# Layer 1's edge one-hots in the expert stage: compared with numbers kept in PSUM, the column one-hots kept in PSUM in pieces of seven columns

## The chip, the core and the metric

One core of a Trainium2 chip runs the whole program. The time is the device time of one execution in microseconds (us), from the median of several runs. A profile of one execution gives the spans, waits and durations of every instruction on TensorE (PE, with its weight loads PEld), VectorE (DVE), ScalarE (ACT), GpSimd (POOL) and the queue of SyncE (SP).

## What is computed

The reference is a model of two layers over 3125 nodes of width 256. Each layer is a graph part and a feed-forward part, each added to its input after a layer norm:

```python
x = x + _L0_gnn_ref(_layernorm(x), edge_index, edge_weight, ...)   # 53125 edges, 4 heads
x = x + _L0_ffn_ref(_layernorm(x)[None], ...)[0]                   # 16 experts, 2 per node, 256 -> 512 -> 256
x = x + _L1_gnn_ref(_layernorm(x), ..., src, dst, edge_type_200)   # relations, scatter-add over dst
x = x + _L1_ffn_ref(_layernorm(x)[None], ...)[0]                   # chosen half of the nodes, 256 -> 1024 -> 256
```

Layer 0's feed-forward part (the expert stage) is the one that matters here:

```python
probs = jax.nn.softmax(logits, axis=-1)
top_probs, top_idx = jax.lax.top_k(probs, 2)
hidden = jax.nn.silu(x @ w1[e]) * (x @ w2[e])
expert_out = hidden @ w3[e]
```

Layer 1's graph part needs its 53125 edges in the order of their target rows. That order is made on the chip, and for layer 1 it is made while the expert stage runs.

## The kernel before

**The expert stage.** The nodes are grouped by expert into 64 tiles of 128 rows (MT = 64). The stage is a pipeline written out step by step, each engine with its own program of the steps s. For a tile t, SP loads the three weight blocks of its expert (512 KB each, line 1675, three tiles of buffers). POOL gathers the tile's 128 rows by an indirect DMA (line 1688, into `xs`, four tiles of buffers) and, at the end, scatters the tile's result rows (line 1697). PE turns the rows (line 1777), multiplies them with w1 and w2 (line 1789, 32 matmuls) and the hidden rows with w3 (line 1799, 8 matmuls). ACT copies the turned rows (line 1752), takes the Silu of the w1 product (the gate, line 1758) and copies the result out (line 1765). DVE multiplies the gate with the w2 product in PSUM (the hidden product, line 1718). In step s PE does the w1 and w2 products of tile s and then the w3 product of tile s-1, so a hidden product has about one tile's time before PE asks for it.

**The sort of layer 1's edges beside it.** The edges lie in 17 blocks of 25 columns on 125 partitions. Every third step, from step 7 on, DVE works on one block. `select` (lines 630 to 645, one step earlier) gives each edge its place. `mark` (lines 666, 671, 675) makes one-hots of it: `rows1`, a compare of the edge's row with the numbers 0 to 108 (125 x 2725), `cols1`, a compare of its column with the numbers 0 to 31 (125 x 800), and `moved1`, the product of `cols1` with the edge's four value planes (125 x 3200). The number row `iota` and all three results lie in SBUF. PE then places the block with 25 matmuls two steps later (line 685), DVE keeps the result a step after that (lines 701 and 702, before the next `mark`), and POOL sends it out with four indirect DMAs (line 712), two in each of two steps. In POOL's program of a step stand the gather, the scatter of results, and then the two DMAs of records, if there are any.

In `mark`, a `link` behind an instruction makes DVE wait until it has ended; the compare of rows has none, so the next instruction may start behind it at once. The profile's names go by memory, not by the kernel's views: `acc` in the expert stage is scratch in SBUF that holds `rows1`, `cols1` and `moved1`, `zero` is gate and hidden rows, `sort_ps` is the PSUM tile of which bank 2 (`psPut`) takes the placed block, `sort_oh` the turned rows, `ln_xn` the gathered rows, `hot_run` and `XN` hold weights, `ln_xT` the result rows, `records` the sorted edges.

Of the kernel before, what the change touches and what calls it, by code (L numbers as in the profile page):

```python
# [16 lines left out]
ALU = mybir.AluOpType  # L17
# [3 lines left out]
P = 128  # L21
# [5 lines left out]
class Chain:  # L27
# [10 lines left out]
    def link(self, ins):  # L38
        ins.then_inc(self.sem, 1)
        self.n += 1  # L40
        self.eng.wait_ge(self.sem, self.value())
# [9 lines left out]
def build(nc, a, out):  # L51
# [4 lines left out]
    EP = next(p for p in range(P, 0, -1) if E % p == 0)  # L56
    EC = E // EP
    H, _, O = a["L0_gnn_Ws"].shape
    R = a["L1_gnn_rel_emb"].shape[0]
    NE, _, FH = a["L0_ffn_w1"].shape  # L60
    FF = a["L1_ffn_w1"].shape[1]
    KD = D // P
# [23 lines left out]
    def sb(name, shape, dt=F32, c=ctx):  # L86
        return c.enter_context(nc.sbuf_tensor(name, shape, dt))
# [6 lines left out]
    def sem(name):  # L94
        phase_sems.append(nc.alloc_semaphore(name=name))
        return phase_sems[-1]
# [18 lines left out]
    iota = sb("iota", [P, R])  # L115
# [77 lines left out]
    class Dense:  # L193
# [5 lines left out]
        def __init__(self, tag, c, width):  # L199
            self.width, self.leaving = width, None  # L200
            self.pipeline, self.locate, self.back = by_tiles
            self.xn = sb(tag + "_xn", [P, CH, D], c=c)
            self.xT = sb(tag + "_xT", [P, CH, KD, P], c=c)
            self.psT = ps(tag + "_psT", [P, 2, 512], c)
            self.psF = ps(tag + "_psF", [P, 2, 512], c)
            self.spread, self.std, self.normed, self.turned, self.copied, self.product, self.used = (
                sem(tag + "_" + n) for n in ("spread", "std", "normed", "turned", "copied", "product", "used"))
# [189 lines left out]
    CB = 25  # L397
# [4 lines left out]
    COLS = 4 * CK  # L402
    ROWS = -(-(EP * CB + NT * 2 * (CK - 1)) // COLS)
# [31 lines left out]
    def span(flat, at, n, *shape):  # L435

        names = " ".join("abcd"[:len(shape)])
        return flat[0:shape[0] if n is None else n, at:at + int(np.prod(shape))]\
            .rearrange(f"p ({names}) -> p {names}", **dict(zip("abcd", shape)))

    class EdgeSort:
# [5 lines left out]
        def __init__(self, l, hot, run, field, tot):  # L447
            self.l, self.tpu, self.nf = l, TPUS[l], FIELDS[l]
            self.hot, self.run = (m[0:EP, :].rearrange("p (k b c) -> p k b c", k=NBLK, b=NB) for m in (hot, run))
            self.flat_hot, self.flat_run = hot, run  # L450
            self.field, self.tot, self.planes = field, tot, None
            self.kept_numbers = None

        def keep_places(self, c):
# [203 lines left out]
        def mark(self, dve, link, k, rows, cols, moved):  # L658

            v = nc.vector  # L660
            at = slice(k * CB, (k + 1) * CB)
            bufs = rows.shape[1]
            if k >= bufs:
                dve.wait_ge(self.put, k - bufs + 1)
            full = [EP, CB, ROWS]
            v.tensor_tensor(rows[:, k % bufs, :, :], self.pos[:, 1, at].unsqueeze(2).to_broadcast(full),
                            iota[0:EP, 0:ROWS].unsqueeze(1).to_broadcast(full), ALU.is_equal)
            full = [EP, CB, COLS]
            if k >= 1:
                dve.wait_ge(self.marked, k)  # L670
            link(v.tensor_tensor(cols[:, :, :], self.pos[:, 2, at].unsqueeze(2).to_broadcast(full),
                                 iota[0:EP, 0:COLS].unsqueeze(1).to_broadcast(full), ALU.is_equal))
            source = self.field if self.planes is None else self.planes
            full = [EP, CB, source.shape[2], COLS]
            v.tensor_tensor(moved[:, k % bufs, :, :, :], cols[:, :, :].unsqueeze(2).to_broadcast(full),  # L675
                            source[:, at, :].unsqueeze(3).to_broadcast(full), ALU.mult).then_inc(self.marked, 1)

        def place(self, pe, k, rows, moved, psum):

            pe.wait_ge(self.marked, k + 1)  # L680
            if k >= 1:
                pe.wait_ge(self.kept, k)
            bufs, width = rows.shape[1], moved.shape[3] * COLS
            for c in range(CB):
                ins = pe.matmul(psum[0:ROWS, 0:width], rows[:, k % bufs, c, :],  # L685
                                moved[:, k % bufs, c, :, :].rearrange("p f c -> p (f c)"),
                                start=(c == 0), stop=(c == CB - 1))
            ins.then_inc(self.put, 1)
# [95 lines left out]
        def keep_units(self, dve, psum):  # L784
# [9 lines left out]
    es1 = EdgeSort(1, flat_hot, flat_run, sb("field1", [EP, EC, FIELDS[1]], c=c1),  # L794
                   sb("tot1", [EP, NBLK, NB], BF16, c=c1))
    keyb1 = sb("keyb1", [EP, EC], BF16, c=c1)

    with ExitStack() as c:
# [15 lines left out]
        moved = work[0:EP, 2 * CB * ROWS:].rearrange("p (k c f j) -> p k c f j", k=2, c=CB, f=FIELDS[0])  # L814
        cols = sb("cols", [EP, CB, COLS], c=c)
# [420 lines left out]
    with ExitStack() as c2:  # L1236
# [138 lines left out]
        with ExitStack() as c:  # L1375
# [33 lines left out]
            shifted, exped, moved = sem("shifted"), sem("exped"), sem("moved")  # L1409
# [202 lines left out]
            with ExitStack() as cc:  # L1612
# [6 lines left out]
                at = WD * FH // P * D  # L1619
# [7 lines left out]
                nrows, ncols = CB * ROWS, CB * COLS  # L1627
                half = spent[:, :].bitcast(BF16)
                rows1 = span(half, 0, EP, 1, CB, ROWS)
                cols1 = span(half, nrows, EP, CB, COLS)  # L1630
                moved1 = span(half, nrows + ncols, EP, CB * 4 * COLS).rearrange(
                    "p (k c f j) -> p k c f j", k=1, c=CB, f=4)
                at_planes = nrows + nrows % 2 + 5 * ncols
# [17 lines left out]
                psX, psH1, psH2 = dn.psT[:, 0, :], dn.psF, psE[:, 0:2, :]  # L1651
                psY = srt.psum, dn.psT[:, 1, :]
                psPut = psE[:, 2, :]
                banks1 = [dn.psF[:, 0, :], dn.psF[:, 1, :], psPut]

                mark_at = {7 + 3 * k: k for k in range(NBLK)}
# [7 lines left out]
                with nc.Block() as block:  # L1664
# [42 lines left out]
                    @block.vector  # L1707
                    def _(dve):
                        v = nc.vector
                        link = Chain(dve, chain).link  # L1710

                        for s in range(MT + 1):
                            if s < MT:
                                dve.wait_ge(S["gated"], s + 1)
                                dve.wait_ge(S["h2"], s + 1)
                                if s >= 2:
                                    dve.wait_ge(S["y"], s - 1)
                                v.tensor_tensor(hid[:, s % 2, :], gate[:, s % 2, :], psH2[:, s % 2, :], ALU.mult)\  # L1718
                                    .then_inc(S["hidden"], 1)
                            if s == 2:  # L1720
                                es1.starts(link, spent, counts[:, 0, :], counts[:, 1, :])
                            if s == 3:
                                es1.units(link, spent)
                            if s == 4:
                                es1.chunks(link, spent)
                            if s == 5:
                                es1.unit_starts(link, spent)
                            if s == 6:
                                es1.keep_units(dve, psPut)
                                es1.split(link, numi1, planes1)  # L1730
                            if s in keep_at:
                                if keep_at[s] == 0:
                                    dve.wait_ge(cleared, 1)
                                es1.keep_planes(dve, keep_at[s], psPut, ordered1)
                            if s in select_at:
                                es1.select(link, select_at[s], 1, chosen1, chosen1[:, 1, :, :])
                            if s in mark_at:
                                k = mark_at[s]
                                es1.mark(dve, link, k, rows1, cols1, moved1)
                        es1.number_rows(dve, link, lines1, rowi1, rowb1)  # L1740
                        es1.unpack(dve, link, banks1, seg[1][:, :], other[1][:, :],
                                   (etype1[:, :],))
# [69 lines left out]
    with ExitStack() as c4:  # L1812
# [3 lines left out]
        with ExitStack() as c:  # L1816
            wl = sb("wl", [P, KD, 2 * D], c=c)
            with ExitStack() as cc:
# [16 lines left out]
                moved = sem("norm_moved")  # L1835
# [622 lines left out]
```

## Time and profile before

| | |
|---|---|
| median of 3 runs | 2415.15 us (2413.93 to 2418.41) |
| the profiled execution | 2413.54 us, of which 2411.8 us span |
| busy share of the span | PE 73%, DVE 75%, POOL 59%, ACT 28% |
| mean granted TensorE clock | 0.785 |

The difference of 1.7 us between the profiled execution's time and its span lies ahead of the first and behind the last instruction. The busy shares are means over all stages of the program; a stage has to be read by itself.

### The profile page before, as it was taken

Reading aid. Unit: us, or ns where it says so; the run is one execution under the profiler, and the core shown is the slowest. Engines: PE = TensorE matmul, PEld = TensorE weight load, DVE = VectorE, ACT = ScalarE, POOL = GpSimd, SP = SyncE. Lnnn points to the kernel's source line nnn. Section 1 sums busy time; section 2 is a strip of 40 time slices with the busy share of each in tenths; the row PEclk is TensorE's granted clock in tenths of the full one; section 3 lists DMA queues with packets and bytes.
Section 4 is the critical chain, followed back from the end, with each engine's and each line's share of the span. In section 5 each row is a group of like instructions: output and inputs, shape, how many; then the busy total and the mean of one; then the engine's idle time right before and its main releaser. Section 6 shows DMA issues by size and latency. Waiting matters only on the chain. (4 is left out here: it accounts for less than half of the span.)

```text
span 2411.8 us, 40334 instructions
## 1 busy us (share of the span) xinstructions
PE 1757.8 (73%) x9823; PEld 1305.5 (54%) x9823; DVE 1814.4 (75%) x4733; ACT 675.3 (28%) x1960; POOL 1424.7 (59%) x1204
## 2 busy tenths in 40 slices
PE   0799677786777754798988966566676677668997
PEld 0799444454444433688888854334343344336776
DVE  8998798888989877576666527677777777765395
ACT  0000100000000012111111116565555566535231
POOL 0588577777777720368888830677777777710300
PEclk9955777767666655899999986677778877678999
DMA  3011454544444431788888972577777777731101
GB/s 104 2 3 4 110 177 131 132 131 129 124 121 123 127 61 38 236 288 259 265 255 272 266 228 90 174 201 205 206 203 203 205 204 204 191 51 38 28 0 53
DMA packets 212784, 352.18 MB, mean 146 GB/s; under 512 B 49312, under 2 KB 122460, under 8 KB 212572
## 3 DMA queue, kind: packets, MB, share of 16 engines
q0 software_dynamic: 74656, 168.91, 27.9%
q1 hardware_dynamic: 138044, 182.21, 24.5%
q8 instruction: 45, 0.74, 0.1%
q14 instruction: 39, 0.32, 0.0%
HBM read 324.66 MB, written 26.36 MB: 146 GB/s over the span
## 5 line engine op out<-in xcount | busy, mean ns | idle before, releaser
L1069 POOL DMA_INDIRECT e_rows<-table,e_gidx x904 | 898.4, 994 | 277.0 <-issue 257.8
L1308 PE MATMUL e_psO<-e_rows,e_oh 128*128 128x260 f32 x880 | 361.2, 570 | 38.8 <-DVE acc L1134 34.8
L1134 DVE TENSOR_TENSOR acc<-acc,e_psO 128x260 f32 (+1 forms) x672 | 331.7, 494 | 37.0 <-PE e_psO L1308 5.4
L1308 PEld LDWEIGHTS e_psO<-e_rows,e_oh 128*128 128x128 f32 x880 | 219.5, 272 | 124.2 <-DVE acc L1134 74.0
L1209 PE MATMUL e_psA<-e_own_of_unit,e_ohT 128*128 (+2 forms) x904 | 107.7, 178 | 236.3 <-DVE e_ohT L1107 121.6
L2130 PE MATMUL e_psO<-e_rows,e_oh 128*128 128x456 bf16 x464 | 213.2, 459 | 85.9 <-DVE e_oh L2090 85.9
L1209 PEld LDWEIGHTS e_psA<-e_own_of_unit,e_ohT 128*128 128x128 bf16 x904 | 80.4, 99 | 341.4 <-issue 331.5
L712 POOL DMA_INDIRECT records<-ordered,s_chunk x68 | 151.5, 2228 | 100.7 <-DVE s_chunk L610 69.1
L685 PE MATMUL sort_ps<-work 125*109 125x64 f32 x850 | 154.6, 381 | 40.7 <-DVE work L675 35.5
L2030 ACT ACTIVATE away<-iota_b,etype 128x200 bf16<-128x200 bf16 x464 | 176.0, 450 | 4.1 <-issue 0.7
L1688 POOL DMA_INDIRECT ln_xn<-token_rows,slot_row x64 | 108.9, 1702 | 113.4 <-POOLq L102 92.7
L685 PEld LDWEIGHTS sort_ps<-work 125*109 125x109 f32 x850 | 152.1, 295 | 43.8 <-DVE work L675 37.1
L1718 DVE TENSOR_TENSOR zero<-zero,sort_ps 128x512 f32<-128x512 f32 x64 | 43.8, 686 | 169.6 <-PE sort_ps L1789 113.1
L1296 ACT ACTIVATE e_psA<-e_sc 128x16 f32<-128x16 f32 x110 | 20.6, 187 | 537.7 <-DVE e_sc L1287 537.7
L2132 PE MATMUL e_psO<-e_rows,e_oh 128*128 128x256 bf16 x464 | 159.8, 344 | 0.0
L2131 PE MATMUL e_psO<-e_rows,e_oh 128*128 128x256 bf16 x464 | 158.7, 342 | 0.0
L1697 POOL DMA_INDIRECT chosen_rows<-ln_xT,slot_row x64 | 104.4, 1631 | 73.2 <-ACT ln_xT L1765 58.6
L2090 DVE TENSOR_SCALAR e_oh<-iota_b,seg,inverse 128x128 bf16<-128x128 bf16 x464 | 114.5, 322 | 29.3 <-DVE inverse L2085 29.0
L1304 DVE TENSOR_TENSOR e_rows<-e_rows,e_psA 128x1024 f32<-128x1024 f32 x110 | 133.1, 1210 | 0.0
L1789 PE MATMUL ln_psF<-sort_oh,hot_run 128*128 128x128 f32 x1024 | 131.5, 284 | 1.1 <-ACT sort_oh L1752 0.7
L712 POOL DMA_INDIRECT records<-XN,s_chunk x68 | 117.3, 1725 | 20.7 <-issue 20.7
L1789 PEld LDWEIGHTS ln_psF<-sort_oh,hot_run 128*128 128x128 f32 x1024 | 125.8, 200 | 2.1 <-issue 1.1
(386 smaller groups left out, 3661.2 us busy)
## 6 DMA issues: line engine op xcount, KB each, us to landing
hot_run<-in_L_ffn_w_dram SPq DMA_DIRECT2D x107, 512.0 KB, 5.8
XN<-in_L_ffn_w_dram SPq DMA_DIRECT2D x85, 512.0 KB, 4.4
e_edge_row<-edge_rows SPq DMA_DIRECT2D x116, 256.0 KB
e_rows<-table,e_gidx POOLq DMA_INDIRECT x904
e_edge_row<-edge_rows SPq DMA_DIRECT2D x110, 128.0 KB
table<-frow SPq DMA_DIRECT2D x25, 192.5 KB, 2.2
table<-frow SPq DMA_DIRECT2D x25, 130.0 KB, 1.9
token_rows<-ln_xn SPq DMA_DIRECT2D x25, 128.0 KB, 1.7
```

What stands on the lines that cost most here:

```text
L685: ins = pe.matmul(psum[0:ROWS, 0:width], rows[:, k % bufs, c, :], moved[:, k % bufs, c, :, :].rearrange("p f c -> p (f c)"), start=(c == 0 ...
L712: pool.indirect_dma_start(out=rec_d[self.l][k % n], out_offset=bass.IndirectOffsetOnAxis(ap=self.chunk[0:SROWS, k, j:j + 1], axis=0), in_= ...
L1069: pool.indirect_dma_start(out=rows[:, r, t, 0:width], out_offset=None, in_=table, in_offset=bass.IndirectOffsetOnAxis(ap=gidx[:, r, t:t + ...
L1134: v.tensor_tensor(d, d, psO[:, units * (r % (4 // units)) + j, 0:accw], ALU.add).then_inc(S["added"], 1)
L1209: ins = pe.matmul(out, ohT[:, r % 2, t, :], seen[:, :, bass.ds(g * units + t // tpu, 1)] .rearrange("p k a -> p (k a)"), start=True, stop= ...
L1304: v.tensor_tensor(f, f, spread(psA, r).unsqueeze(3).to_broadcast([P, TPG, H, O]), ALU.mult)\
L1308: return pe.matmul(out[:, 0:A0], oh[:, r, t, :], rows[:, r, t, :], start=start, stop=stop)
L1789: ins = pe.matmul(p_[:, s % 2, m * P:(m + 1) * P], w[r][:, j, m * P:(m + 1) * P], xsT[:, s % 2, j, :], start=(j == 0), stop=(j == KD - 1))
L2030: ins = nc.scalar.activation(away[:, t, :], iota_b[:, :], ACT.Abs, scale=-1.0, bias=etype1[:, bass.ds(g * TPG + t, 1)])
L2130: pe.matmul(out[:, 0:A1], lhs, row[:, 2 + 2 * D:T1 + R], start=start, stop=False)
L2131: pe.matmul(out[:, 0:D], lhs, row[:, 2:2 + D], start=False, stop=False)
L2132: return pe.matmul(out[:, 0:D], lhs, row[:, 2 + D:2 + 2 * D], start=False, stop=stop)
```

## The change

The numbers 0 to 127 are copied once, in step 6, into columns 128 to 255 of PSUM bank 2 (`number1`). In layer 1's `mark`, both compares take the numbers from there. `cols1` moves to columns 256 to 479 of the same bank, in 4-byte elements where it was bf16, with room for seven of a block's 25 columns; the new `mark_parts` makes the column one-hots and their products in four pieces of 7, 7, 7 and 4 columns, each instruction linked to the next. `rows1` and `moved1` stay in SBUF as before. Layer 0's sort, which runs the same `mark`, keeps its form. No wait on another engine is added or removed.

```diff
             full = [EP, CB, ROWS]
+            number = iota if self.number is None else self.number
             v.tensor_tensor(rows[:, k % bufs, :, :], self.pos[:, 1, at].unsqueeze(2).to_broadcast(full),
-                            iota[0:EP, 0:ROWS].unsqueeze(1).to_broadcast(full), ALU.is_equal)
+                            number[0:EP, 0:ROWS].unsqueeze(1).to_broadcast(full), ALU.is_equal)
+            if self.number is not None:
+                self.mark_parts(link, k, cols, moved, number)
+                return
...
+        def mark_parts(self, link, k, cols, moved, number):
+
+            v = nc.vector
+            half = cols.shape[1]
+            for lo in range(0, CB, half):
+                n = min(half, CB - lo)
+                at = slice(k * CB + lo, k * CB + lo + n)
+                full = [EP, n, COLS]
+                link(v.tensor_tensor(cols[:, 0:n, :], self.pos[:, 2, at].unsqueeze(2).to_broadcast(full),
+                                     number[0:EP, 0:COLS].unsqueeze(1).to_broadcast(full), ALU.is_equal))
+                full = [EP, n, self.planes.shape[2], COLS]
+                ins = v.tensor_tensor(moved[:, 0, lo:lo + n, :, :], cols[:, 0:n, :].unsqueeze(2).to_broadcast(full),
+                                      self.planes[:, at, :].unsqueeze(3).to_broadcast(full), ALU.mult)
+                if lo + n < CB:
+                    link(ins)
+            ins.then_inc(self.marked, 1)
...
-                cols1 = span(half, nrows, EP, CB, COLS)
...
+                number1 = psPut[:, 4 * COLS:4 * COLS + P]
+                cols1 = psPut[0:EP, 2 * P:2 * P + 7 * COLS].rearrange("p (c j) -> p c j", j=COLS)
...
                                 es1.split(link, numi1, planes1)
+                                link(v.tensor_copy(number1, iota[:, 0:P]))
+                                es1.number = number1
```

The DVE's program of one `mark` in the expert stage, from the hidden product ahead of it to those behind it, before the change (a row is line, operation, what it writes and reads by the profile's names, partitions x elements):

```order
L1718 TENSOR_TENSOR zero<-zero,sort_ps 128x512
L666 TENSOR_TENSOR acc<-s_pos,iota 125x2725
L671 TENSOR_TENSOR acc<-s_pos,iota 125x800
L675 TENSOR_TENSOR acc<-acc 125x3200
L1718 TENSOR_TENSOR zero<-zero,sort_ps 128x512 x2
```

All three instructions of the `mark` read their two inputs from SBUF (`s_pos`, `iota` and `acc` lie there). The same place of the DVE's program with the change (line numbers behind the edit have moved by up to 23):

```order
L1741 TENSOR_TENSOR zero<-zero,sort_ps 128x512
L667 TENSOR_TENSOR acc<-s_pos,sort_ps 125x2725
L690 TENSOR_TENSOR sort_ps<-s_pos,sort_ps 125x224
L693 TENSOR_TENSOR acc<-sort_ps,acc 125x896
L690 TENSOR_TENSOR sort_ps<-s_pos,sort_ps 125x224
L693 TENSOR_TENSOR acc<-sort_ps,acc 125x896
L690 TENSOR_TENSOR sort_ps<-s_pos,sort_ps 125x224
L693 TENSOR_TENSOR acc<-sort_ps,acc 125x896
L690 TENSOR_TENSOR sort_ps<-s_pos,sort_ps 125x128
L693 TENSOR_TENSOR acc<-sort_ps,acc 125x512
L1741 TENSOR_TENSOR zero<-zero,sort_ps 128x512 x2
```

Between the same two hidden products stand nine instructions instead of three, over the same number of elements, each with one input in PSUM and one in SBUF; four of them write PSUM.

## Rows read from the trace of the kernel before

**Rows 1.** The page: 40 slices of the span, 60.3 us each, busy tenths.
```profile
POOL 0588577777777720368888830677777777710300
```

**Rows 2.** Stretches of the expert stage, from start to end in us.
```profile
core 0: us, PE busy (x) PEld busy (x) DVE busy (x) ACT busy (x) POOL busy (x), PEclk, DMA share, GB/s
1042.00:1366.00 324.00, 289.81 (x2337) 273.18 (x2337) 214.10 (x236) 61.07 (x138) 271.73 (x150) 0.97 0.86 263
1366.00:1415.00 49.00, 46.40 (x362) 43.44 (x361) 13.25 (x15) 10.18 (x24) 33.88 (x24) 1.00 0.94 283
1360.00:1400.00 40.00, 38.08 (x313) 35.70 (x312) 16.55 (x21) 7.98 (x18) 32.99 (x24) 1.00 0.98 295
```

**Rows 3.** Lines 1688, 1697, 712 from 1042 to 1366: ns min/median/max, idle before.
```profile
L1688 POOL DMA_INDIRECT ln_xn<-token_rows,slot_row x45: 972/1020/4732, 1042.4 to 1361.5; - x45
...
  issue: 13.4, 44
...
L1697 POOL DMA_INDIRECT chosen_rows<-ln_xT,slot_row x46: 986/1007/4724, 1041.0 to 1362.8; - x46
...
L712 POOL DMA_INDIRECT records<-XN,s_chunk x59: 1470/1522/5104, 1059.7 to 1364.5; - x59
```

**Rows 4.** Timeline around one mark: start us, us, engine, line.
```profile
1350.58 2.99 DVE L666 TENSOR_TENSOR acc<-s_pos,iota 125x2725 bf16<-125x2725 int32 x1
...
1351.93 3.40 POOL L1697 DMA_INDIRECT chosen_rows<-ln_xT,slot_row  x1 [0.81 <-ACT ln_xT L1765]
...
1353.48 0.99 DVE L671 TENSOR_TENSOR acc<-s_pos,iota 125x800 bf16<-125x800 int32 x1
1354.50 3.49 DVE L675 TENSOR_TENSOR acc<-acc 125x3200 bf16<-125x3200 bf16 x1
...
1355.63 3.76 POOL L712 DMA_INDIRECT records<-XN,s_chunk  x1 [0.30 <-issue]
...
1357.91 0.68 DVE L1718 TENSOR_TENSOR zero<-zero,sort_ps 128x512 f32<-128x512 f32 x1
...
1360.58 1.89 PE L1799 MATMUL ln_psT<-XN,zero 128*128 128x256 f32 x8
```

**Rows 5.** What PE waited for from 1042 to 1415: us, times, longest.
```profile
PE ln_psT L1777 <- DMA ln_xn<-token_rows,slot_row: 33.8, 18, 3.4
PE sort_ps L1799 <- DVE zero L1718: 2.1, 1, 2.1
```

**Rows 6.** The gate: line 1758 to 1367 and in all, then three in a row.
```profile
L1758 ACT ACTIVATE zero<-ln_psF x47: 597/597/598, 1042.4 to 1366.0; 128x512 f32<-128x512 f32 x47
...
L1758 ACT ACTIVATE zero<-ln_psF x64: 597/597/598, 987.4 to 1414.9; 128x512 f32<-128x512 f32 x64
...
1098.48 0.60 ACT L1758 ACTIVATE zero<-ln_psF 128x512 f32<-128x512 f32 x1 [1.35 <-PE ln_psF L1789]
1104.00 0.60 ACT L1758 ACTIVATE zero<-ln_psF 128x512 f32<-128x512 f32 x1 [1.35 <-PE ln_psF L1789]
1111.00 0.60 ACT L1758 ACTIVATE zero<-ln_psF 128x512 f32<-128x512 f32 x1 [1.40 <-PE ln_psF L1789]
```

**Rows 7.** DVE groups by line and form: busy us, mean ns.
```profile
L1304 DVE TENSOR_TENSOR e_rows<-e_rows,e_psA 128x1024 f32<-128x1024 f32 x110 | 133.1, 1210 | 0.0
...
L675 DVE TENSOR_TENSOR acc<-acc 125x3200 bf16<-125x3200 bf16 x17 | 59.4, 3495 | 0.6
...
L666 DVE TENSOR_TENSOR acc<-s_pos,iota 125x2725 bf16<-125x2725 int32 x17 | 50.8, 2990 | 0.0
...
L671 DVE TENSOR_TENSOR acc<-s_pos,iota 125x800 bf16<-125x800 int32 x17 | 16.8, 986 | 0.0
...
L640 DVE TENSOR_TENSOR chosen<-chosen 125x650 f32<-125x650 f32 x17 | 14.2, 836 | 0.6
```

**Rows 8.** Timeline in layer 0's graph stage, DVE and POOL.
```profile
504.05 1.21 DVE L1304 TENSOR_TENSOR e_rows<-e_rows,e_psA 128x1024 f32<-128x1024 f32 x1
504.14 0.95 POOL L1069 DMA_INDIRECT e_rows<-table,e_gidx  x1 [0.30 <-issue]
```

More of the change, by code:

```diff
@@ L450, in __init__ @@
             self.flat_hot, self.flat_run = hot, run
-            self.field, self.tot, self.planes = field, tot, None
+            self.field, self.tot, self.planes, self.number = field, tot, None, None
             self.kept_numbers = None
@@ L1653, in build @@
                 psPut = psE[:, 2, :]
+                number1 = psPut[:, 4 * COLS:4 * COLS + P]
+                cols1 = psPut[0:EP, 2 * P:2 * P + 7 * COLS].rearrange("p (c j) -> p c j", j=COLS)
+                assert ROWS <= P and 4 * COLS <= P
                 banks1 = [dn.psF[:, 0, :], dn.psF[:, 1, :], psPut]
```

## The prediction

> **What bounds the kernel now.** I read the page's slices first, then the busy times by stretch, then the instructions of POOL, PE's waits, and one `mark` in order of time. The whole program lasts 2411.8 us in the trace, and the change touches only the expert stage, about 980 to 1430. There POOL's slices, the 17th to the 24th, stand at 8 of ten for most of the stage [rows 1], though POOL does no arithmetic in it: it only issues indirect DMAs. From 1042 to 1366, the time in which the marks run, POOL is busy 271.7 us with 150 of them [rows 2]. Between two lie 0.30 us (13.4 us over 44) [rows 3], so 45 us more: 317 of 324 us. POOL is full. It is full because some of its instructions are long: their medians are 1.02, 1.01 and 1.52 us, their longest 4.7 to 5.1 us. At the medians the 150 would take 45 x 1.02 + 46 x 1.01 + 59 x 1.52 = 182 us; 90 us are stretch [rows 3].
>
> One `mark` shows where the stretch comes from [rows 4]. A POOL DMA starts at 1351.93 under the row compare (1350.58 to 1353.57), and ends at 1355.33, which is 0.86 us after the column compare ended at 1354.47. The next starts at 1355.63 under the product, which ends at 1357.99, and ends 1.40 us after that. Each sits until DVE leaves a gap and then does about its usual work. These three DVE instructions read two operands from SBUF.
>
> PE, which would otherwise set the pace, waits 33.8 us for gathered rows, 18 times, and 2.1 us for a hidden product [rows 5]. Two gates in a row stand 5.52 us apart when PE does not wait, and 7.00 when a block is placed between [rows 6]; so three tiles need 18.04 us of PE, 6.01 each. Measured are 323.6 us for 46 tiles [rows 6], 7.03 each. With 16 placements among the 46 the floor is 46 x 5.52 + 16 x 1.48 = 277.6; 46.0 us are lost. They are accounted for: the waits of 33.8 (a little of it behind 1366) and 2.1, and 0.03 x 324 = 9.7 for a granted clock of 0.97, where behind 1366 it is 1.00 [rows 2], come to 45.6.
>
> **What the change removes.** Row compare, column compare and product each keep one SBUF input, the other comes from PSUM. Does POOL run beside such an instruction? Line 1304 reads SBUF and PSUM, 1.21 us, and the indirect DMA issued 0.09 us into it takes 0.95 us, the usual [rows 8]. So the marks should no longer hold POOL. What still does is `select`, three compares of about 0.84 us [rows 7], at most 2.5 us per three tiles. POOL's three tiles are then 3 x (1.02 + 1.01 + 0.60) + 4 x (1.52 + 0.30) = 15.2 us [rows 3], at most 17.7 with the whole of `select`, under PE's 18.04. Gathers run ahead again by up to three tiles and PE's waits for them go.
>
> The Trainium skill, "SBUF — State Buffer", section "Who interferes with whom", says that VectorE's second SBUF input shares a read interface with GpSimd, but also, marked as inferred, that a tensor_tensor does not stall descriptor generation, since that needs the write interface. By the second sentence the marks would not be what stretches POOL, and the time would stay near 2415; it is a rival below. The stretches that end with the compares [rows 4] speak against it.
>
> **What the change adds.** From the 2725 and 800 elements in 2.990 and 0.986 us [rows 7] a DVE compare costs 1.041 ns an element and 0.153 us besides; the product of 3200 in 3.495 costs 0.16 besides. A PSUM input does not change this: line 1304's 1024 elements would be 1.219 us by it, and take 1.210. The nine new instructions are 2.99 + (0.83 + 4 x 0.153) + (3.33 + 4 x 0.16) = 8.40; with some 0.03 us at each of eight links (as between 1354.47 and 1354.50 [rows 4]) about 8.6 us, where the `mark` took 7.41 (1350.58 to 1357.99). So 1.2 us more per mark, 20 us of DVE in all. Nothing in this trace writes PSUM from DVE, nor reads and writes one bank in one instruction. Nothing excludes that the 800 elements in four pieces are slower; a gain there is excluded, since DVE needs a clock for each element. The nearest rows are line 1304's (no extra); the other end is half the rate, +0.83 us per mark. I take no extra, as line 1304 shows a PSUM operand at full rate.
>
> What hides the 1.2 us: behind the `mark` on DVE stands the next hidden product (1357.91 to 1358.59), and PE asks for it at 1360.58 [rows 4]. That is 2.0 us of slack; 0.8 remains, and at half rate for the column pieces none. The block's placement comes a tile later still. The one place without cover is the first mark, where PE already waits the 2.1 us [rows 5]: +1.2 there, and 0.29 us (128 x 1.041 + 0.153) for the copy of the numbers in the step ahead. Together 1.5 us. The gap on DVE is otherwise idle time: 214 of 324 us are busy [rows 2], 233 will be.
>
> **What bounds next.** The DMA engines. Their share is 0.86 over 324 us [rows 2], or 279 us for 46 tiles: 6.06 us of full use a tile, as much as PE's 6.01. They are not used in full: the shares where POOL's backlog is being worked off are 0.94 and 0.98 [rows 2]. At 0.96 a tile takes 6.31 us, 46 take 290.3, and 33.3 are saved. At 1.0, or with PE as the bound, 46 tiles cost about 278 to 279, plus DVE's 2.1 that stays: some 43. At 0.94 it is 6.45 a tile and 27. From the 47th gate to the last of the 64, 1366.0 to 1414.9 [rows 6], eight tiles take 48.9 us where PE needs 45.6 with one placement; half of these 3.3 come back, 1.5. The sum: 33.3 + 1.5 - 1.5 = 33.3 us, from the profiled 2413.5 to **2380**. That execution lies 1.6 us under the median of the runs; I let the number stand.
>
> **The rivals.**
> 1. *DMA binds harder* (0.15). Once gathers are prompt, weights and gathers compete all the time, and weights come late: PE's waits change from rows to weights. For it: behind 1366, at a share of 0.94, a tile still takes 48.9 / 8 = 6.1 us with one placement among eight, where PE needs 5.7, though POOL is still catching up there. Against it: no wait of PE for weights is among the rows of now [rows 5]. At 6.7 us a tile 308 us, 15 saved: 2398.
> 2. *DVE becomes the bound* (0.05), the case that ends slower. If DVE ran at half rate with a PSUM operand, all of a mark's 6725 elements would cost 7.0 us more, 15.6 in all. Of the 8.2 us added 2.0 are covered, and PE waits 6.2 at each of 17 marks: +105 - 33, or 2485. It decides the sign where a mark exceeds 7.4 + 2.0 (slack) + 2.0 (33 over 17), 11.4 us. Line 1304's rate speaks against it; that it is only read, not written, PSUM leaves it open.
> 3. *POOL stays held* (0.03). If the new instructions hold POOL as the old ones do, the lock lasts 1.2 us longer at each mark with POOL full: +20, 2434. Rows 8 speak against it.
> 4. *The stretch has another cause* (0.03): POOL stays as it is and DVE's extra is covered but for 1.5: 2415. The ends of the stretches [rows 4] speak against it.
>
> The forecast, 2368 to 2390, has 0.74.
>
> **How the numbers follow.** A measurement of this kernel can tell about 0.2%, 5 us, from no change. The likeliest case has its own range from PE's floor (43 + 3.3 - 1.5 = 45 saved, 2368) to a DMA share of 0.94 with a little of DVE's uncovered (27 + 0.5 - 4 = 23 saved, 2390). For 8 in 10 the first rival has to be in: 2368 to 2399. Faster has the forecast and the first rival, 0.89; slower the second and third, 0.08; same the fourth, 0.03.
>
> **What would show it.** POOL's instructions at 1.0 and 1.5 us beside the marks, with at most 2 us where they meet `select`; POOL waiting for result copies (line 1697 for ACT) through the stage where it now waits for nothing; PE's wait for gathered rows near zero; gates 5.5 and 7.0 us apart, 6.0 to 6.4 a tile; DMA share 0.94 or more; marks of 8.6 us. It would be wrong if marks take over 9.4 us and PE waits for hidden products, if PE's waits turn to weights, or if POOL's long instructions stay.

## The result and the profile after

The changed kernel takes 2374.0 us (median of 8 runs, 2370.49 to 2379.04) against 2417.95 (8 runs) of the kernel before: a ratio of 0.9819, 95% interval 0.9803 to 0.9835, or 44 us less. Forecast were 2380, and 2368 to 2399. The profiled execution took 2373.1 us, 2371.4 of it span. The page, POOL's slices, to set beside [rows 1]:

```profile
span 2371.4 us, 40437 instructions
...
POOL 0488577777777740137676600777777777700300
```

In the expert stage POOL stands at 6 and 7 where it stood at 8. The stretches of the stage after, as in [rows 2]:

```profile
core 0: us, PE busy (x) PEld busy (x) DVE busy (x) ACT busy (x) POOL busy (x), PEclk, DMA share, GB/s
1042.00:1326.00 284.00, 280.57 (x2339) 267.67 (x2338) 229.50 (x331) 59.64 (x138) 190.68 (x152) 0.99 0.95 300
```

PE is busy 280.6 of 284 us, and behind the first mark its gates stand 5.52, 5.52 and 7.00 us apart almost throughout, as where it waits for nothing: it has become the bound. POOL issues 152 DMAs in 191 us, 12.5 for ten of them where [rows 2] has 18.1. The gate, as in [rows 6], and what PE waited for from 1042 to 1380, as in [rows 5]:

```profile
L1783 ACT ACTIVATE zero<-ln_psF x47: 597/597/598, 1043.3 to 1326.9; 128x512 f32<-128x512 f32 x47
```

```profile
PE sort_ps L1824 <- DVE zero L1741: 3.3, 1, 3.3
PE ln_psF L1814 <- ACT sort_oh L1777: 2.7, 3, 1.2
```

The same 46 tiles take 283.5 us where they took 323.6. The 33.8 us of waits for gathered rows are gone from the list. The wait for the first mark's hidden product has grown from 2.1 to 3.3. POOL's three kinds of DMA from 1029 to 1327, ns minimum, median, maximum, as in [rows 3]:

```profile
L1711 POOL DMA_INDIRECT ln_xn<-token_rows,slot_row x48: 970/1008/1041, 1030.6 to 1324.8; - x48
...
L1720 POOL DMA_INDIRECT chosen_rows<-ln_xT,slot_row x49: 984/1002/1577, 1029.2 to 1326.1; - x49
...
L733 POOL DMA_INDIRECT records<-XN,s_chunk x60: 1470/1522/2145, 1061.0 to 1322.3; - x60
```

The medians are those of before; the maxima of 4.7 to 5.1 us have become 1.0 to 2.1. One mark in order of time, DVE, POOL and the first PE instruction that waits for the hidden product behind it, as in [rows 4]:

```profile
1075.52 0.69 DVE L1741 TENSOR_TENSOR zero<-zero,sort_ps 128x512 f32<-128x512 f32 x1 [2.17 <-PE sort_ps L1814]
...
1076.39 2.98 DVE L667 TENSOR_TENSOR acc<-s_pos,sort_ps 125x2725 bf16<-125x2725 int32 x1
1077.74 0.99 POOL L1720 DMA_INDIRECT chosen_rows<-ln_xT,slot_row  x1 [2.64 <-ACT ln_xT L1790]
1079.03 1.52 POOL L733 DMA_INDIRECT records<-XN,s_chunk  x1 [0.31 <-issue]
1079.29 0.39 DVE L690 TENSOR_TENSOR sort_ps<-s_pos,sort_ps 125x224 f32<-125x224 int32 x1
1079.71 1.09 DVE L693 TENSOR_TENSOR acc<-sort_ps,acc 125x896 bf16<-125x896 f32 x1
...
1080.86 1.48 POOL L733 DMA_INDIRECT records<-XN,s_chunk  x1 [0.30 <-issue]
...
1082.65 1.01 POOL L1711 DMA_INDIRECT ln_xn<-token_rows,slot_row  x1 [0.30 <-issue]
...
1083.96 1.00 POOL L1720 DMA_INDIRECT chosen_rows<-ln_xT,slot_row  x1 [0.30 <-issue]
...
1084.29 0.69 DVE L693 TENSOR_TENSOR acc<-sort_ps,acc 125x512 bf16<-125x512 f32 x1
1084.89 0.68 DVE L1741 TENSOR_TENSOR zero<-zero,sort_ps 128x512 f32<-128x512 f32 x1
...
1086.19 1.89 PE L1824 MATMUL sort_ps<-XN,zero 128*128 128x256 f32 x8
```

Five DMAs run beside one mark, each in its usual time; before, two were in it and both were held. The mark lasts from 1076.39 to 1084.98, 8.59 us. The hidden product ends at 1085.57 and PE asks for it at 1086.19: 0.6 us are left. The new forms on DVE (busy us, mean ns), as in [rows 7]:

```profile
L693 DVE TENSOR_TENSOR acc<-sort_ps,acc 125x896 bf16<-125x896 f32 x51 | 55.8, 1093 | 1.7
L667 DVE TENSOR_TENSOR acc<-s_pos,sort_ps 125x2725 bf16<-125x2725 int32 x17 | 50.7, 2985 | 0.0
...
L690 DVE TENSOR_TENSOR sort_ps<-s_pos,sort_ps 125x224 f32<-125x224 int32 x51 | 20.1, 394 | 1.2
```

The row compare takes 2.985 us with its numbers in PSUM and took 2.990 in SBUF. In these forms neither reading nor writing PSUM shows a cost on DVE.

### The profile page after: what moved, and what is told of

The parts are those of the page before. It is cut to its first block and busy times, and to the rows that moved or that the text cites. A ratio compares the mean times of both kernels' runs of the same rounds, so it can differ in the third digit from the quotient of the medians.

```text
span 2371.4 us, 40437 instructions
## 1 busy us (share of the span) xinstructions
PE 1738.7 (73%) x9823; PEld 1288.9 (54%) x9823; DVE 1830.1 (77%) x4836; ACT 673.6 (28%) x1960; POOL 1330.6 (56%) x1204
## 5 line engine op out<-in xcount | busy, mean ns | idle before, releaser
L1329 PE MATMUL e_psO<-e_rows,e_oh 128*128 128x260 f32 x880 | 356.4, 562 | 40.4 <-DVE acc L1155 36.0
L2155 PE MATMUL e_psO<-e_rows,e_oh 128*128 128x456 bf16 x464 | 221.3, 477 | 87.5 <-DVE e_oh L2115 87.5
L1329 PEld LDWEIGHTS e_psO<-e_rows,e_oh 128*128 128x128 f32 x880 | 214.6, 268 | 127.4 <-DVE acc L1155 78.6
L706 PE MATMUL sort_ps<-work 125*109 125x64 f32 x850 | 147.2, 368 | 47.8 <-DVE work L679 44.2
L706 PEld LDWEIGHTS sort_ps<-work 125*109 125x109 f32 x850 | 144.7, 283 | 50.9 <-DVE work L679 45.9
L2157 PE MATMUL e_psO<-e_rows,e_oh 128*128 128x256 bf16 x464 | 164.0, 353 | 0.0
L2156 PE MATMUL e_psO<-e_rows,e_oh 128*128 128x256 bf16 x464 | 163.6, 353 | 0.0
L1720 POOL DMA_INDIRECT chosen_rows<-ln_xT,slot_row x64 | 65.1, 1018 | 126.3 <-ACT ln_xT L1790 116.5
L1711 POOL DMA_INDIRECT ln_xn<-token_rows,slot_row x64 | 63.7, 996 | 113.4 <-POOLq L102 92.7
L733 POOL DMA_INDIRECT records<-XN,s_chunk x68 | 110.7, 1628 | 21.0 <-issue 21.0
```

Of the source, the lines that this page charges most:

```text
L733: pool.indirect_dma_start(out=rec_d[self.l][k % n], out_offset=bass.IndirectOffsetOnAxis(ap=self.chunk[0:SROWS, k, j:j + 1], axis=0), in_= ...
L1329: return pe.matmul(out[:, 0:A0], oh[:, r, t, :], rows[:, r, t, :], start=start, stop=stop)
L2155: pe.matmul(out[:, 0:A1], lhs, row[:, 2 + 2 * D:T1 + R], start=start, stop=False)
L2156: pe.matmul(out[:, 0:D], lhs, row[:, 2:2 + D], start=False, stop=False)
L2157: return pe.matmul(out[:, 0:D], lhs, row[:, 2 + D:2 + 2 * D], start=False, stop=stop)
```

## The experiments

The theory on record: each DVE instruction with two SBUF operands holds POOL's indirect DMAs, one with an operand in PSUM does not, so POOL falls under PE's 18.04 us per three tiles. The strongest rival that the prediction had not named: the pieces alone, with their gaps, do it. Ratios are to the kernel before, run on the same chip.

### Which part of the change does it

**Numbers alone.** Both compares from PSUM, the columns whole in SBUF as before:

```diff
-            if self.number is not None:
-                self.mark_parts(link, k, cols, moved, number)
-                return
...
-                                 iota[0:EP, 0:COLS].unsqueeze(1).to_broadcast(full), ALU.is_equal))
+                                 number[0:EP, 0:COLS].unsqueeze(1).to_broadcast(full), ALU.is_equal))
...
-                cols1 = psPut[0:EP, 2 * P:2 * P + 7 * COLS].rearrange("p (c j) -> p c j", j=COLS)
+                cols1 = span(half, nrows, EP, CB, COLS)
```

> Both compares take their numbers from PSUM, but the column one-hots stay in SBUF, whole, and the product of 3200 elements reads two SBUF operands as before. Theory (each VectorE instruction with two SBUF operands holds GpSimd's DMAs while it runs, one with an operand in PSUM does not): only the 3.5 us of the product hold, of 7.4 per mark; about three quarters of it, as before, lengthen GpSimd's work: 15.2 + 0.5 (select) + 2.6 = 18.3 us per three tiles against TensorE's 18.04, so nearly the whole gain: 2374 to 2386 us. Rival (the pieces with their gaps are what lets GpSimd in, not PSUM): no pieces here, so as before, 2410 to 2420.

2377.1 us, ratio 0.9823 (0.9797 to 0.9849). The theory's range holds it: as far as the interval tells, the whole gain, without pieces. Its stretch:

```profile
1042.00:1326.00 284.00, 278.68 (x2300) 264.77 (x2299) 216.29 (x234) 59.45 (x138) 220.71 (x149) 0.99 0.95 298
```

POOL needs 14.8 us for ten DMAs, more than with the whole change, since the product still holds it (17 of its DMAs start under a product, the longest takes 4.60 us), and that does not matter: PE is the bound.

**Pieces alone.** Everything in SBUF, columns in the four linked pieces:

```diff
-                                link(v.tensor_copy(number1, iota[:, 0:P]))
-                                es1.number = number1
+                                es1.number = iota
...
-                cols1 = psPut[0:EP, 2 * P:2 * P + 7 * COLS].rearrange("p (c j) -> p c j", j=COLS)
+                cols1 = span(half, nrows, EP, 7, COLS)
```

> The column one-hots and products in pieces of seven columns as in the change, but numbers and one-hots in SBUF, so each instruction reads two SBUF operands. Theory: each still holds GpSimd, but only until the next gap, at most 1.1 us; the row compare holds 3.0. Part of the gain: GpSimd at 19 to 20 us per three tiles, 2390 to 2405 us. Rival one (the gaps are all of it): as the change, 2370 to 2378. Rival two (GpSimd does not get in at such short gaps): a hold of 8.6 us where it was 7.4, 2420 to 2440.

2371.5 us, ratio 0.9800 (0.9771 to 0.9829): the first rival's number, and the theory's range was missed. PSUM is not needed, if DVE leaves gaps that POOL can use. Its stretch, two of its DVE forms, and the DMA that starts under a row compare:

```profile
1042.00:1326.00 284.00, 280.04 (x2334) 267.08 (x2334) 229.65 (x330) 59.77 (x139) 217.32 (x151) 0.99 0.97 300
```

```profile
L693 DVE TENSOR_TENSOR acc<-acc 125x896 bf16<-125x896 bf16 x51 | 55.8, 1095 | 1.8
...
L690 DVE TENSOR_TENSOR acc<-s_pos,iota 125x224 bf16<-125x224 int32 x51 | 20.4, 401 | 1.2
```

```profile
1113.07 2.99 DVE L667 TENSOR_TENSOR acc<-s_pos,iota 125x2725 bf16<-125x2725 int32 x1
1114.42 2.80 POOL L1719 DMA_INDIRECT chosen_rows<-ln_xT,slot_row  x1 [0.83 <-ACT ln_xT L1788]
```

The holds are still there, this DMA takes 2.80 us; only their price was set too high. POOL is at 14.4 us for ten, where the theory had 16 to 17 (its 19 to 20 less the 3.0 between DMAs). DVE's instructions take what they take from PSUM (1.095 against 1.093 us): DVE is not held in its turn.

**Rows alone.** The kernel before with one operand of one instruction elsewhere, so nothing but the place of the row compare's numbers (and the one copy that puts them there):

```diff
             v.tensor_tensor(rows[:, k % bufs, :, :], self.pos[:, 1, at].unsqueeze(2).to_broadcast(full),
-                            iota[0:EP, 0:ROWS].unsqueeze(1).to_broadcast(full), ALU.is_equal)
+                            number[0:EP, 0:ROWS].unsqueeze(1).to_broadcast(full), ALU.is_equal)
```

> Only the row compare takes its numbers from PSUM; the column compare and the product are as before the change, in SBUF and whole. Theory (GpSimd's three tiles cost 15.2 us and what the holds add; in the run with both numbers in PSUM the 3.5 us product added 2.4): a little more than there, 18.0 to 18.6 against TensorE's 18.04, 2376 to 2386 us. Rival (the holds count by their whole length, 4.5 us of 7.4): half of the gain, 2390 to 2400.

2376.0 us, ratio 0.9826 (0.9795 to 0.9857). That is the lower end of the theory's range, and far from the rival's. Its stretch, and one mark:

```profile
1042.00:1326.00 284.00, 281.12 (x2351) 267.98 (x2351) 216.18 (x237) 60.27 (x140) 226.21 (x151) 1.00 0.96 301
```

```profile
1128.57 2.98 DVE L667 TENSOR_TENSOR acc<-s_pos,sort_ps 125x2725 bf16<-125x2725 int32 x1
1129.92 0.98 POOL L1717 DMA_INDIRECT chosen_rows<-ln_xT,slot_row  x1 [0.67 <-ACT ln_xT L1787]
1131.21 1.52 POOL L730 DMA_INDIRECT records<-XN,s_chunk  x1 [0.30 <-issue]
1131.47 0.98 DVE L672 TENSOR_TENSOR acc<-s_pos,iota 125x800 bf16<-125x800 int32 x1
1132.49 3.49 DVE L676 TENSOR_TENSOR acc<-acc 125x3200 bf16<-125x3200 bf16 x1
1133.03 4.30 POOL L730 DMA_INDIRECT records<-XN,s_chunk  x1 [0.30 <-issue]
```

This is the plainest evidence that the place of the second operand holds POOL: the same instruction at the same length (2.985 against 2.990 us), the same gaps, and POOL's ten DMAs fall from 18.1 to 15.0 us. From 1030 to 1366, 39 of its DMAs start under a row compare and the longest takes 1.56 us, where before 15 of 16 were held, for up to 5.1; the product, which still reads two operands from SBUF, holds the records for 4.30 us in the same mark.

### How a hold ends

**A link alone**, behind the row compare of the kernel before:

```diff
-            v.tensor_tensor(rows[:, k % bufs, :, :], ...
+            ins = v.tensor_tensor(rows[:, k % bufs, :, :], ...
+            if self.planes is not None:
+                link(ins)
```

> The kernel before with nothing but a link behind layer 1's row compare, so that a gap stands between it and the column compare. Theory (held until the next gap): the row compare's 27 us and the product's 38 us of stretch stay, against 90 in all before: 19.3 us per three tiles, 6.45 a tile where it was 7.03: 2385 to 2398 us. Rival (a gap of some 0.03 us is too short to matter): 2412 to 2422.

2415.1 us, ratio 0.9994 (0.9975 to 1.0013): no change. The theory's number was missed, and the rival's was met, but not for the rival's reason:

```profile
1042.00:1326.00 284.00, 257.16 (x2037) 242.92 (x2036) 187.55 (x205) 53.46 (x121) 236.24 (x129) 0.95 0.85 261
```

```profile
1096.59 2.99 DVE L666 TENSOR_TENSOR acc<-s_pos,iota 125x2725 bf16<-125x2725 int32 x1
1097.00 3.46 POOL L1699 DMA_INDIRECT chosen_rows<-ln_xT,slot_row  x1 [0.30 <-issue]
1099.62 0.99 DVE L673 TENSOR_TENSOR acc<-s_pos,iota 125x800 bf16<-125x800 int32 x1
1100.64 3.49 DVE L677 TENSOR_TENSOR acc<-acc 125x3200 bf16<-125x3200 bf16 x1
1100.76 4.22 POOL L1690 DMA_INDIRECT ln_xn<-token_rows,slot_row  x1 [0.30 <-issue]
```

The gap at 1099.6 does let the DMA in: it ends at 1100.46, 0.88 us later, under the column compare. But the next DMA comes 0.30 us behind it, at 1100.76, just under the product, and is held to the product's end. Before, the first one was let in behind the column compare and ran under the product, and the next was held for the rest of it. One DMA goes in per gap either way; the time that POOL works within a mark is the same. I had counted which runs hold, and left out that the next DMA is held in its turn.

**The product cut in two as well**, all in SBUF:

```diff
-            v.tensor_tensor(moved[:, k % bufs, :, :, :], cols[:, :, :].unsqueeze(2).to_broadcast(full), ...
+            cuts = [0, CB] if self.planes is None else [0, 13, CB]
+            for lo, hi in zip(cuts, cuts[1:]):
+                ...
+                if hi < CB:
+                    link(ins)
```

> The kernel before, all in SBUF, with a link behind layer 1's row compare and the product in two linked halves: five gaps a mark in place of two, the longest run without a gap 3.0 us instead of 4.0. Theory (a held DMA goes in at the next gap on VectorE, so only the run it falls into counts): the row compare adds about 27 us over the stage and the rest 12 to 18, GpSimd at 17.8 to 18.3 us per three tiles: 2370 to 2382 us, with nothing in PSUM. Rival (PSUM or many small pieces are needed): 2400 to 2418.

2402.6 us, ratio 0.9927 (0.9903 to 0.9951). The theory missed here too, by 20 us, and the rival's range holds it, at its lower end: some 40% of the gain for one more gap that a DMA can use.

```profile
1042.00:1326.00 284.00, 264.87 (x2116) 250.50 (x2116) 199.61 (x229) 55.35 (x127) 228.13 (x136) 0.96 0.88 273
```

Put together, from these stretches (and the same one of the kernel before: 237.81 us for 131 DMAs), with 0.30 us between two DMAs [rows 3]; the last column is from the first and the last gate between 1060 and 1326:

| kernel | POOL, ten DMAs + 3.0 us | measured us per three tiles |
|---|---|---|
| before | 18.2 + 3.0 = 21.2 | 21.1 |
| a link alone | 18.3 + 3.0 = 21.3 | 21.2 |
| link and product in two | 16.8 + 3.0 = 19.8 | 20.1 |
| rows alone | 15.0 + 3.0 = 18.0 | 18.2 |
| numbers alone | 14.8 + 3.0 = 17.8 | 18.2 |
| pieces alone | 14.4 + 3.0 = 17.4 | 18.1 |
| the change | 12.5 + 3.0 = 15.5 | 18.1 |

Above 18.04 us the stage follows POOL; below it follows PE, and what POOL is spared further buys nothing.

### What bounds beside POOL

**DVE: pieces of two columns**, to use up the cover.

```diff
-                cols1 = psPut[0:EP, 2 * P:2 * P + 7 * COLS].rearrange("p (c j) -> p c j", j=COLS)
+                cols1 = psPut[0:EP, 2 * P:2 * P + 2 * COLS].rearrange("p (c j) -> p c j", j=COLS)
```

> The change with pieces of two columns: 26 instructions in place of 8, a mark of about 12.1 us by 0.153 us and 0.03 us of link for each. GpSimd is not held. Theory (2.0 us of cover over a mark of 7.4 us, as the prediction has it): TensorE waits 2.7 us for a hidden product at each of 17 marks, 46 us: 2415 to 2425 us. Rival (VectorE's work has more cover than that, since only one tile in three has a mark): 2372 to 2385.

2436.9 us, ratio 1.0076 (1.0049 to 1.0103): slower than the kernel before, and by 12 us more than expected. Its stretch, its waits, and one mark:

```profile
1042.00:1326.00 284.00, 242.68 (x1910) 227.79 (x1909) 227.25 (x506) 48.84 (x114) 149.95 (x125) 0.95 0.80 248
```

```profile
PE sort_ps L1824 <- DVE zero L1741: 26.4, 8, 6.8
PE ln_psT L1824 <- DVE zero L1741: 23.3, 9, 2.8
```

```profile
1088.53 2.98 DVE L667 TENSOR_TENSOR acc<-s_pos,sort_ps 125x2725 bf16<-125x2725 int32 x1
...
1100.56 1.27 DVE L1741 TENSOR_TENSOR zero<-zero,sort_ps 128x512 f32<-128x512 f32 x2
...
1101.29 2.83 PE L1824 MATMUL sort_ps<-XN,zero 128*128 128x256 f32 x8 [2.80 <-DVE zero L1741]
```

The mark lasts 12.1 us and PE waits at 17 places, 49.7 us in all, 6.8 at the first and about 2.7 at each of the others: the cover of 2.0 us holds. What was left out is the clock: granted 0.95 over the stretch, and behind this wait the eight matmuls take 2.83 us where they take 1.89 [rows 4]; 0.04 of 284 us against the change's 0.99 is 11 us. These waits of PE cost more than their own length.

**DMA: half of w3's matmuls left out.**

```diff
-                                for m in range(FH // P):
+                                for m in range(FH // P // 2):
```

> The change with half of the matmuls with w3 left out (so half of each expert's output; all weights are still loaded): TensorE's floor falls from 18.04 to 15.2 us per three tiles. It measures what bounds next. Theory of the prediction (a DMA share times time is a fixed amount of work, 5.84 to 6.06 us a tile): the stage keeps its length within 6 us, 2368 to 2378. Rival (the share stretches and shrinks with the load, there is room in the DMA engines): gates 5.3 to 5.7 us apart and 15 to 30 us less.

2352.0 us (one run), 22 less than the change: the time is the rival's, the distance of the gates (below) is not within its 5.3 to 5.7. A stretch from gate to gate, and one of the change behind its first mark:

```profile
1062.30:1323.00 260.70, 240.73 (x2087) 228.48 (x2086) 221.08 (x319) 58.22 (x136) 191.62 (x154) 0.99 1.01 324
```

```profile
1055.52:1326.85 271.33, 271.23 (x2267) 259.12 (x2266) 219.34 (x315) 58.27 (x135) 187.52 (x149) 1.00 0.97 305
```

```profile
L1783 ACT ACTIVATE zero<-ln_psF x46: 597/597/598, 1062.3 to 1323.0; 128x512 f32<-128x512 f32 x46
```

The gates are 260.7 / 45 = 5.79 us apart at a DMA share of 1.01, full by this measure: 5.85 us of full use a tile. In the change it is 271.3 / 45 = 6.03 us at 0.97, 5.85 as well, and in the kernel before 0.86 x 7.03 = 6.05. So the share times the time fell with the change and then stayed, and the DMA engines bound at about 5.8 us a tile, not at 6.1 or more. That these engines are the bound here is read from their share: the list of PE's waits puts its idle time under other names (15.7 us in this stretch under "issue" and ACT's copies, 3.8 under DVE). With PE at 6.01 they are the next bound, near behind.

### A version that beats both

After the change PE still loses time to three lumps of DVE's sort: its starts in step 2, and `select` and the first mark in steps 6 and 7. Two moves:

```diff
-                mark_at = {7 + 3 * k: k for k in range(NBLK)}
+                mark_at = {8 + 3 * k: k for k in range(NBLK)}
...
+                        es1.starts(link, spent, counts[:, 0, :], counts[:, 1, :])
                         for s in range(MT + 1):
...
-                            if s == 2:
-                                es1.starts(link, spent, counts[:, 0, :], counts[:, 1, :])
```

> The change, and besides the starts of the sort ahead of the stage's first step instead of in step 2, and every mark one step later (from step 8 on). With the change TensorE sets the pace except where VectorE's sort comes in one lump: 10.56 us between two gates in step 2 (5.0 lost), 6.77 and 12.20 around the first mark (1.2 and 5.2 lost). Theory: these go, 2374 - 11 = 2361 to 2366 us. Rival: the weights are not loaded sooner and DMA takes back what TensorE gains, 2370 to 2376.

2360.1 us, ratio 0.9748 (0.9722 to 0.9774), 0.9 us under the theory's range. The rival fell: DMA does not take it back.

```profile
990.00:1326.00 336.00, 334.94 (x2763) 319.87 (x2764) 260.59 (x381) 72.56 (x169) 208.30 (x171) 1.00 0.97 308
```

PE is busy 334.9 of 336 us and no wait for DVE is left. The same moves with rows alone:

> Only the row compare's numbers in PSUM (no column part, no pieces), with the starts of the sort ahead of the first step and every mark one step later. Theory (GpSimd under TensorE's 18.04 us per three tiles is enough, the columns' part of the change buys nothing more): as the run that has the whole change with the same two moves, 2357 to 2364 us. Rival (at 18.0 us GpSimd is too close to TensorE, some gathers come late): 2366 to 2375.

2368.4 us, ratio 0.9773 (0.9752 to 0.9793). The median lies in the rival's range and the two intervals overlap, so whether the columns' part buys something here stays open by the times. In the profiled execution PE is nearly as busy as with the whole change, and the rival's late gathers are there, but small:

```profile
1042.00:1326.00 284.00, 282.56 (x2349) 268.87 (x2348) 214.17 (x232) 61.14 (x141) 226.08 (x150) 1.00 0.97 305
```

```profile
PE ln_psT L1798 <- DMA ln_xn<-token_rows,slot_row: 1.5, 4, 0.5
```

The 46 tiles from the tenth gate on take 279.0 us, against 277.8 with the whole change and the same moves. That is 1.1 us of the 13.6 between the two profiled executions; 7.2 of them lie ahead of the first gate, where both kernels do the same.

And the moves on the kernel before:

> The kernel before, all in SBUF, with the starts ahead of the first step and every mark one step later, nothing else. Theory (GpSimd at 21.1 us per three tiles bounds the stage from the first marks on; only what lies ahead of them comes back, some 5 us of step 2): 2408 to 2416 us. Rival (TensorE's waits for VectorE cost the same in either kernel, 11 us): 2402 to 2407.

2405.2 us, ratio 0.9933 (0.9913 to 0.9953): the rival's range, not the theory's.

```profile
1042.00:1326.00 284.00, 255.83 (x2063) 241.75 (x2061) 187.15 (x209) 53.80 (x122) 237.02 (x132) 0.97 0.88 268
```

POOL is full as before (18.0 us for ten). From the first gate to that of tile 9, 54.9 us became 49.0; the next 46 tiles took 320.2 in place of 323.6, the first mark's wait and its clock among it. That is 9.4 us, the theory had 5. The profiled spans differ by 5.7 us, the ratio says 16: the profiled execution of the kernel before lies at the short end of its runs (2413.5 us), that of this kernel is the longest of four (2407.8). What makes the rest is open.

## Why the prediction was right, and where it was off

**What bounds.** POOL full, its long DMAs held by the marks: borne out by the run with rows alone. **What the change removes:** the holds of the marks ended, POOL's three tiles came to 15.5 us where 15.2 to 17.7 were forecast, and the waits for gathered rows went from 33.8 us to none. One operand of one instruction moved to PSUM took POOL's DMAs from 18.1 to 15.0 us for ten. So the sentence of the Trainium skill ("SBUF — State Buffer", "Who interferes with whom") by which a tensor_tensor does not stall descriptor generation is not what this chip does here. The other rule of that section, a shared read interface for the second SBUF input, agrees with it.

**What it adds:** a mark of 8.6 us was forecast, 8.59 came; 0.8 us of cover was to remain, 0.6 did. The first mark's wait grew by the 1.2 us forecast, but the gates around it went from 9.41 to 12.20, 2.8 us: the clock behind the wait was not counted. PE had stood idle for 3.3 us, and from 1050 to 1054 its granted clock is 0.65, mostly the lower of its two levels (1.2 and 2.4 GHz); the w3 product and the placement there take 2.87 and 2.41 us, where they took 1.99 and 1.64 behind the wait of 2.1.

**What bounds next** is the step that was mis-sized. "At 0.96 a tile takes 6.31 us" took 6.06 us of full use of the DMA engines a tile over from the kernel before. The share came about as assumed, 0.95 over the 46 tiles, but at 283.5 / 46 = 6.16 us a tile, 5.86 of full use; behind the first mark it is 6.03 at 0.97, with the gates at PE's floor. So PE bounds, not the DMA engines. The term of 33.3 us was 40.1 in the 46 tiles, with the longer first mark in it; without that 42.9, the "some 43" that the prediction gives for PE as the bound. The other two terms were off the other way: the eight tiles behind them took 49.1 us as before (48.9), where 1.5 were to come back, and the first mark cost 2.8 where 1.2 were forecast. PE's waits in those eight tiles, 2.7 us on the list under ACT, begin after the turned rows it names are ready (one copy ends at 1343.73, PE starts at 1344.28), so they belong to something else, by what is left the transfer of a weight block; that was not tried.

**The number.** 2380 is 6 us from the measured 2374.0, but the saving is further off: 33 us forecast, 44 measured by the medians (40.4 between the two profiled executions). The 2413.5 from which it was taken off lies 4.4 us under the median of the kernel's eight runs, and that makes the time look better than the saving. This part is luck.

**The rivals.** DMA binding harder did not happen: it would at 5.8 us a tile. DVE as the bound fell with the rate of the new forms; its price was about right where it was made to happen (2.8 us of wait for a mark of 12.1), less the clock. POOL staying held, and another cause, fell with the rows alone. The rival that should have stood there is that a part would do: the prediction gave the whole gain to all three instructions' operands, and either the row compare alone or the pieces alone suffice.

## What to carry to other kernels

Where POOL issues DMAs all the time and some of its instructions are several times their median, look at what DVE runs beside them: here an instruction with two SBUF operands held them until DVE's next gap, or its next instruction with an operand in PSUM. One operand in PSUM, or a cut into pieces about as long as one DMA's own work, freed POOL, and only as much was worth doing as brought it under the next bound. Work out that bound from the engine that shows it (PE's gates without a wait), not from a share of the DMA engines in the slower kernel.

## What the runs showed of the hardware

- A tensor_tensor of DVE with both operands in SBUF holds POOL's indirect DMAs, one with an operand in PSUM does not: 15 of the 16 that began under the row compare were held before, none of 39 with its numbers in PSUM.
- One held DMA goes in at each gap of DVE, even one of 0.03 us, and then takes 0.83 to 0.90 us (a gather or scatter) or 1.34 to 1.44 (records). A second gap 1.02 us behind the first, less than that and the 0.30 us to the next DMA, was worth nothing (the link alone).
- DVE is not held by POOL: the pieces in SBUF took 1.095 and 0.401 us, those in PSUM 1.093 and 0.394.
- DVE reading and writing one PSUM bank in one instruction runs at the usual rate: 224 elements in 0.394 us, where 0.153 + 224 x 1.041 ns gives 0.386.
- The DMA engines' share times the time per tile was 0.86 x 7.03 = 6.05 us before, 0.95 x 6.16 = 5.86 after, and 1.01 x 5.79 = 5.85 with half of w3's matmuls.
